# Adjacency built 64 targets at a time from two one-hots of the source, transposed in the same block, and layer-norm rows read from PSUM

### Which function is being tuned?

```python
src = jnp.concatenate([_s, _d, _loop])
dst = jnp.concatenate([_d, _s, _loop])
_o = jnp.argsort(dst, stable=True)
src, dst = src[_o], dst[_o]
...
agg = jax.ops.segment_sum(h[src], dst, num_segments=N)              # layer 0
...
summed = jax.ops.segment_sum(h[src], dst, num_segments=n)           # layer 3
cnt = jax.ops.segment_sum(jnp.ones((src.shape[0],), h.dtype), dst, num_segments=n)
mean = summed / jnp.maximum(cnt, 1.0)[:, None]
...
return (x - m) * jax.lax.rsqrt(v + eps) * g + b                     # added to x, at three places
```

### What does the change do?

Sources are written as a high part (0 to 15) and a low part (0 to 127). A window is 64 targets; a one-hot of 1024 columns stands for target in the window and high part, one of 128 for the low part, and their product has sources' low parts on the partitions, that is, the transposed matrix. ScalarE writes it in place with reordered columns. TensorE transposes each finished block of 128 targets within the same loop, ScalarE's eviction also sums its rows, and the stores are issued from the loop. Tiles are taken in groups of two, through two halves of four slots that a register chooses. Per window, VectorE subtracts a constant from the keys of all edges. Range, start and number of a window's groups stand packed in one word. In the added norms, ScalarE first copies the rows of scale and bias to PSUM, from where VectorE reads them. The range stage has 32 columns instead of 16 and computes key and low part.

```diff
         self.small_top = self.hots[:, :, :, :].rearrange("p a t e -> p (a t e)").bitcast(F32).rearrange(
             "p (t e) -> p t e", t=T)
-        self.table = self.hots[0:1, :, :, :].rearrange("p a t e -> p (a t e)").bitcast(I32)[:, 0:3 * T].rearrange(
-            "p (a b) -> p a b", a=3)
+        self.table = self.hots[0:1, :, :, :].rearrange("p a t e -> p (a t e)").bitcast(I32)[:, 0:N // 64]
...
     order = [(0, 0), (0, 1), (1, 0), (0, 2), (1, 1), (0, 3), (1, 2), (1, 3)]
+    gain_bank, bias_bank = k.bank[0], k.bank[1]
     with nc.Block() as block:
+        @block.scalar
+        def _(act):
+            act.activation(gain_bank, gain, ACT.Copy).then_inc(k.hi.sem, 1)
+            act.activation(bias_bank, bias, ACT.Copy).then_inc(k.hi.sem, 1)
         @block.vector
         def _(dve):
+            dve.wait_ge(k.hi.sem, k.hi.count(2))
             with dve.Fori(0, LOOPS) as i:
                 for s, j in order:
                     t = tile_of(i, j)
...
                     if s == 0:
                         dve.wait_ge(k.lo.sem, i * RING + k.lo.count(j + 1))
-                        ins = dve.scalar_tensor_tensor(y, src[:, t, :], k.meanvar[:, t, 0:1], gain, ALU.subtract,
-                                                       ALU.mult)
+                        ins = dve.scalar_tensor_tensor(y, src[:, t, :], k.meanvar[:, t, 0:1], gain_bank,
+                                                       ALU.subtract, ALU.mult)
                     else:
                         dve.wait_ge(k.step.sem, i * (2 * RING) + k.step.count(1 + order.index((0, j))))
-                        ins = dve.scalar_tensor_tensor(y, y, k.rstd[:, bass.ds(t, 1)], bias, ALU.mult, ALU.add)
+                        ins = dve.scalar_tensor_tensor(y, y, k.rstd[:, bass.ds(t, 1)], bias_bank, ALU.mult, ALU.add)
                     ins.then_inc(k.step.sem, 1)
...
-    done(k, step=2 * T, lo=T)
+    done(k, step=2 * T, lo=T, hi=2)
...
-TAKEN = 4
+TAKEN = 2
 GROUPS = TILES // TAKEN
+WINDOW = 64
+WINDOWS = N // WINDOW
+SLOTS = 2 * TAKEN
...
+            do(dve.tensor_scalar(high, src_f, 1.0 / P, -127.0 / 256.0, ALU.mult, ALU.add))
+            do(dve.tensor_scalar(high, high, MAGIC, MAGIC, ALU.add, ALU.subtract))
+            do(dve.scalar_tensor_tensor(low, high, -float(P), src_f, ALU.mult, ALU.add))
+            do(dve.tensor_scalar(high, high, float(WINDOW * T), None, ALU.add))
+            do(dve.scalar_tensor_tensor(key, dst_f, float(T), high, ALU.mult, ALU.add))
...
+            do(dve.tensor_scalar(row[:, 1, :], row[:, 1, :], 65536.0, None, ALU.mult))
+            do(dve.scalar_tensor_tensor(row[:, 0, :], row[:, 0, :], 256.0, row[:, 2, :], ALU.mult, ALU.add))
+            do(dve.tensor_copy(whole, row[:, 0:2, :]))
+            do(dve.tensor_tensor(table, whole[:, 0, :], whole[:, 1, :], ALU.bitwise_or))
...
-def adjacency_stage(k, dst_f, src_f, table, a):
-    nc = k.nc
-    hot_src = k.big[3][:, 0:TAKEN * N // 2].bitcast(BF16).rearrange("p (s n) -> p s n", s=TAKEN)
-    hot_dst = k.kv[:, 0, 0, :, :]
+def adjacency_stage(k, key, low, table, at):
+    nc, ins = k.nc, k.ins
+    free = k.big[3]
+    hot_key = free[:, 0:SLOTS * WINDOW * T // 2].bitcast(BF16).rearrange("p (s n) -> p s n", s=SLOTS)
+    hot_low = k.kv[:, 0, 0, :, :]
+    rows = free[:, T * D // 2:T * D].bitcast(BF16).rearrange("p (s n) -> p s n", s=4)[:, 0:2, :]
+    parts = k.small[:, 0:NC, :]
+    pairs_of_tiles = T // 2
+    def window_range(eng, b):
+        word = eng.value_load(table[0:1, bass.ds(b, 1)], min_val=0,
+                              max_val=WINDOWS * GROUPS * 65536 + (GROUPS - 1) * 256 + GROUPS)
+        before, first, groups = word // 65536, word // 256 % 256, word % 256
+        return before, first, groups
     with nc.Block() as block:
...
         @block.sync
         def _(sp):
...
+            start_copies(k, sp, [(k.x[:, :, :], ins["x"].rearrange("(t p) d -> p t d", p=P))])
+            with sp.Fori(0, pairs_of_tiles) as i:
+                sp.wait_ge(k.valued.sem, i * 4 + k.valued.count(RING + 4))
+                sp.dma_start(ins["at_dram"][:, :, bass.ts(i, 2 * P)].rearrange("s p n -> p s n"),
+                             at[:, :, bass.ts(i, 2 * P)]).then_inc(k.aux2.sem, 16)
+                for h in range(2):
+                    b = i * 2 + h
+                    sp.wait_ge(k.lo.sem, b * NC + k.lo.count(RING + NC))
+                    sp.dma_start(ins["a_dram"][bass.ds(b, 1), :, :].rearrange("a p n -> p (a n)"),
+                                 rows[:, h, :]).then_inc(k.ring[h].sem, 16)
+            for h in range(2):
+                sp.wait_ge(k.ring[h].sem, k.ring[h].count(16 + 16 * pairs_of_tiles))
+            sp.wait_ge(k.aux2.sem, k.aux2.count(16 * pairs_of_tiles))
+            sp.wait_ge(k.loaded.sem, k.loaded.count(16))
         @block.vector
         def _(dve):
...
+            dve.sem_inc(k.hot_used.sem, SLOTS)
+            dve.sem_inc(k.hot_ready.sem, 1)
+            with dve.Fori(0, WINDOWS) as b:
+                before, first, groups = window_range(dve, b)
+                dve.wait_ge(k.hot_ready.sem, before * (2 * TAKEN) + 1)
+                dve.tensor_scalar(key, key, -float(WINDOW * T), None, ALU.add).then_inc(k.step.sem, 1)
+                dve.wait_ge(k.step.sem, b + k.step.count(1))
+                dve.nop(nofuse=True)
+                with dve.Fori(before, before + groups) as q:
                     group = nc.s_assert_within(q + first - before, 0, GROUPS - 1, skip_runtime_bounds_check_because=(
...
+                        "q runs over as many groups as the window's range has, and the range lies within all groups"))
                     for s in range(TAKEN):
                         e = group * TAKEN + s
+                        slot = q % 2 * TAKEN + s
                         dve.wait_ge(k.hot_used.sem, q * TAKEN + (s + 1))
...
+                        dve.tensor_scalar(hot_low[:, bass.ds(slot, 1), :].rearrange("p a n -> p (a n)"),
+                                          k.iota[:, 0:P], low[:, bass.ds(e, 1)], None,
                                           ALU.is_equal).then_inc(k.hot_ready.sem, 1)
...
+                        dve.tensor_scalar(hot_key[:, bass.ds(slot, 1), :].rearrange("p a n -> p (a n)"),
+                                          k.iota[:, 0:WINDOW * T], key[:, bass.ds(e, 1)], None,
                                           ALU.is_equal).then_inc(k.hot_ready.sem, 1)
+            dve.wait_ge(k.lo.sem, k.lo.count(RING + NC * T))
+            dve.tensor_reduce(k.rdegree[:, :], parts.rearrange("p c t -> p t c"), AX.X, ALU.add
+                              ).then_inc(k.astep.sem, 1)
+            dve.wait_ge(k.astep.sem, k.astep.count(1))
+            dve.tensor_scalar(k.rdegree[:, :], k.rdegree[:, :], 1.0, None, ALU.max).then_inc(k.astep.sem, 1)
+            dve.wait_ge(k.astep.sem, k.astep.count(2))
+            dve.reciprocal(k.rdegree[:, :], k.rdegree[:, :]).then_inc(k.astep.sem, 1)
         @block.tensor
         def _(pe):
...
+            def window(b, v):
+                before, _, groups = window_range(pe, b)
+                pe.wait_ge(k.valued.sem, b + k.valued.count(RING - 1))
+                for c in range(2):
+                    pe.matmul(k.bank[2 * v + c], k.zeros[:, 0:P], k.zeros[:, :], start=True, stop=False,
+                              skip_group_check=True)
+                with pe.Fori(before, before + groups) as q:
+                    for s in range(TAKEN):
+                        slot = q % 2 * TAKEN + s
+                        pe.wait_ge(k.hot_ready.sem, q * (2 * TAKEN) + (2 * s + 3))
+                        for c in range(2):
+                            m = pe.matmul(k.bank[2 * v + c],
+                                          hot_low[:, bass.ds(slot, 1), :].rearrange("p a n -> p (a n)"),
+                                          hot_key[:, bass.ds(slot, 1), c * CH:(c + 1) * CH].rearrange(
+                                              "p a n -> p (a n)"), start=False, stop=False, skip_group_check=True)
+                        m.then_inc(k.hot_used.sem, 1)
+                pe.matmul(k.bank[2 * v + 1], k.zeros[:, 0:P], k.zeros[:, :], start=False, stop=True,
+                          skip_group_check=True).then_inc(k.full.sem, 1)
+            def turned(b):
+                pe.wait_ge(k.valued.sem, b * 2 + k.valued.count(RING + 2))
+                for c in range(NC):
+                    pe.wait_ge(k.lo.sem, b * NC + k.lo.count(c + 1))
+                    for d in range(4):
+                        last = pe.matmul(k.bank[RING + c][:, d * P:(d + 1) * P], at[:, 4 * c + d, bass.ts(b, P)],
+                                         k.ident[:, :], start=True, stop=True)
+                    last.then_inc(k.turned.sem, 1)
+            for v in range(4):
+                window(v, v % 2)
+            turned(0)
+            with pe.Fori(1, pairs_of_tiles) as i:
                 for h in range(2):
...
+                    for v in range(2):
```

(126 more changed lines are left out.)

### What did one profiled run look like?

One profiled execution on the slowest core, in us unless ns is written; L12 is line 12 of the kernel. 1 busy time (PEld: TensorE's weight loads), 2 busy tenths in 40 slices (PEclk: granted clock), 3 DMA queues, 4 the chain that ended last, 5 costly groups with the idle time before them and its releaser, 6 DMA issues. The chain is left out here.

```text
span 6598.6 us, 111430 instructions
## 1 busy us (share of the span) xinstructions
PE 5353.5 (81%) x32296; PEld 2827.7 (43%) x32297; DVE 4118.6 (62%) x6558; ACT 1942.5 (29%) x3376; POOL 1785.2 (27%) x1402
## 2 busy tenths in 40 slices
PE   8979499987897879977787997386879876948898
PEld 3444244443342246643234665243435663423343
DVE  7864811344347978884797888765373676463665
ACT  0142111122120058852005885111231442210221
POOL 0013112000024347743434774100313410220110
PEclk9978699988999989998998999687889997968999
DMA  1030121111113135411313541103020001201101
GB/s 37 0 151 32 43 65 45 53 51 57 45 68 102 41 87 117 104 39 68 108 42 84 120 104 39 39 34 107 25 84 15 0 0 67 83 11 57 38 18 35
DMA packets 364160, 382.24 MB, mean 58 GB/s; under 512 B 197776, under 2 KB 262992, under 8 KB 363008
## 3 DMA queue, kind: packets, MB, share of 16 engines
q1 hardware_dynamic: 364032, 380.69, 19.7%
HBM read 292.35 MB, written 79.89 MB: 56 GB/s over the span
## 5 line engine op out<-in xcount | busy, mean ns | idle before, releaser
L313 PE MATMUL banks<-weights,store 128*128 128x512 bf16 (+3 forms) x7080 | 1414.3, 356 | 162.7 <-PEq L740 49.9
L313 PE MATMUL banks<-store 128*128 128x512 bf16 (+3 forms) x5344 | 1043.4, 345 | 223.2 <-DVE moments L2683 115.5
L525 POOL TENSOR_TENSOR store<-tmp,store 128x512 f32 (+2 forms) x412 | 466.1, 1135 | 2408.0 <-ACT store L501 1687.5
L313 PE MATMUL banks<-store,weights 128*128 (+1 forms) x4368 | 986.2, 388 | 140.5 <-PEq L3036 78.4
L313 PEld LDWEIGHTS banks<-weights,store 128*128 (+1 forms) x7080 | 687.4, 101 | 872.1 <-issue 246.1
L313 PEld LDWEIGHTS banks<-store 128*128 128x128 bf16 (+2 forms) x5344 | 439.6, 98 | 802.1 <-DVE moments L2683 239.3
L2934 ACT ACTIVATE banks<-banks 128x512 f32<-128x512 f32 x1024 | 594.1, 584 | 515.6 <-PE banks L2890 514.1
L313 PEld LDWEIGHTS banks<-store,weights 128*128 128x128 bf16 x4368 | 432.9, 100 | 694.0 <-issue 183.1
L2683 DVE CUSTOM_DVE_ANT_0 store<-banks,store 128x2048 bf16<-128x2048 f32 x256 | 574.8, 2289 | 51.4 <-PE banks L313 18.4
L631 PE MATMUL banks<-identf,tmp 128*128 128x128 f32 x1220 | 254.6, 352 | 380.6 <-DVE tmp L775 172.3
L2828 POOL TENSOR_TENSOR store<-store 128x512 bf16<-128x512 f32 x384 | 439.3, 1157 | 254.8 <-ACT store L2945 254.8
(11 more groups left out here) (367 smaller groups left out, 7123.6 us busy)
## 6 DMA issues: line engine op xcount, KB each, us to landing
store<-k_dram SPq DMA_DIRECT2D x192, 256.0 KB
store<-at_dram SPq DMA_DIRECT2D x80, 512.0 KB, 5.3
store<-xn_dram SPq DMA_DIRECT2D x9, 4096.0 KB
xn_dram<-tmp SPq DMA_DIRECT2D x128, 256.0 KB, 2.0
store<-v_dram SPq DMA_DIRECT2D x64, 512.0 KB
store<-a_dram SPq DMA_DIRECT2D x48, 512.0 KB, 4.7
store<-q_dram SPq DMA_DIRECT2D x96, 128.0 KB, 2.9
store<-q_dram SPq DMA_DIRECT2D x192, 64.0 KB
```

The source lines that it names most:

```text
L313: last = pe.matmul(out, stationary, moving, start=start and n == 0, stop=stop and n == len(pairs) - 1, skip_group_check=True)
L525: pool.tensor_tensor(lo, shaped(k.tmp[0:rows_out, j, 0:cols_out]), hi, ALU.subtract).then_inc(k.lo.sem, 1)
```

### What were the times without the change?

| what | value |
|---|---|
| time, median of 3 runs (lowest to highest) | 6600.12 us (6594.44 to 6601.70) |
| the profiled execution: its time; its span | 6600.64 us; 6598.6 us |
| busy in the span: TensorE, VectorE, ScalarE, GpSimd | 81%, 62%, 29%, 27% |
| 29 to 345 us (adjacency): TensorE busy, VectorE busy, granted TensorE clock | 309.87 us, 275.95 us, 1.00 |
| 345 to 400 us (transposes, stores): the same; moved by DMA | 40.17 us, 41.38 us, 0.52; 305 GB/s |
| first of the added norms, first VectorE instruction to the next block's TensorE | 783.60 to 822.01 us |
| its second VectorE instruction (L755), shortest and longest | 736 ns, 1755 ns |

### Faster or slower?

New time over old: 0.9978, so close to no change.

The changed kernel takes 6584.75 us (12 runs, 6576.55 to 6592.72) against 6600.15 us (12 runs): a ratio of 0.9978, 95% interval 0.9969 to 0.9987. It is 15 us faster, where about 110 us were forecast. The profiled execution took 6585.37 us, with a span of 6583.5 us.

The account below looks back on a forecast made before the run. VectorE was to pace the adjacency: 33 + 187 + 80 + 12 = 312 us to the first norm, 82 us earlier. With 33 us from the norms the saving was 115 us, shaded for register work: 6490 us, 6440 to 6535.

Parts of the forecast that it names:

- Fewer columns, cheaper instructions: Adjacency loop: large one-hot about 0.48 us at 1024 columns, TensorE 0.44 us a tile, VectorE setting the pace at 0.56 us.
- 334 tiles of 128 edges at 0.56 us each, 187 us: Adjacency loop: about as many tiles as before with half the columns, each about 0.56 us on VectorE, 187 us in all.
- register work in the shorter loop: Adjacency loop: the reason given for shading the summed saving of 115 us; no separate size stated.
- 32 window entries at 2.5 us, 80 us: Adjacency loop: 32 entries instead of 16, one register load for three, a subtraction waiting on both sides; 2.5 us each.
- Transposes and stores under the loop, with a tail of 12 us behind it: End of the graph part: transposes, evictions and stores hidden under the adjacency loop, leaving a tail of some 12 us.
- The added norms, 33 us from reading scale and bias out of PSUM: Three added norms: with a PSUM operand about 24 us plus 2 us of copies, 11 us off each, 33 in all.
- The rival, TensorE with gaps at the half clock, 6660 us: Adjacency loop: TensorE drops to half clock, windows about 14 us, 32 of them 450 us, program 6660 us; slower given 0.05.
- start and tail: Graph part: 33 us ahead of the tiles, the range stage growing a little, and some 12 us behind the loop.

### Why was the prediction wrong?

The main cause: the new adjacency loop chooses its slots (the buffers of the one-hots) through registers, and VectorE's sequencer, which handles the register instructions of its stream, works out these addresses at each turn of the loop while VectorE stands idle. 135 turns (167 groups less the 32 that open a window) at 0.62 us make 84 us. With the overlaps that were lost beside it, this ate the gain of halving the one-hots and made the graph part 26.6 us longer. The added norms gave back 38.6 us, and the whole program became 15 us faster.

- **Fewer columns, cheaper instructions.** Forecast: the large one-hot at 0.48 us for 749 ns, two matmuls instead of four per tile, VectorE as the pace. Right: 486 ns, and VectorE's stream set the pace.
- **334 tiles of 128 edges at 0.56 us each, 187 us.** This step failed. It carried the unbroken pace of the old loop, whose slots were fixed, into a loop of two tiles whose slots a register chooses. Measured: 167 groups with 1.30 us of work, 217 us, and 94 us of stands between them, 311 us in all. Of the 94 us, 84 us are the register stands and some 10 us longer waits for TensorE. The work itself is 30 us longer than forecast, for two reasons of about half each. A stand leaves the last one-hot of a group nothing to overlap with. And the first pair of one-hots in a group starts 0.25 us apart, where a pair without slot registers starts 0.17 us apart even behind a stand as long. The prediction did name register work in the shorter loop, and shaded its sum by 5 us for it; stands and lost overlaps cost some 110 us.
- **What shows that it is the registers.** With groups of four and fixed slots, tiles follow at 0.56 us over 46 of 67 turns and the kernel takes 6516.86 us, though it builds 396 tiles instead of 334. The same groups with eight slots by register stand 0.62 us at each turn and take 6547.56 us in their one run. More slots in the changed kernel leave the 0.62 us as it was (6575.73 us, one run), and one more register instruction in VectorE's stream lengthens it to 0.79 us and the kernel by 24 us. So TensorE, which the profile names as the releaser, is not what VectorE stands for, apart from about 10 us that eight slots did remove. The traces also show how the same turn hides or not: with fixed slots its register work begins ahead of the group's last tile (167.4 us, the tile at 167.84), with register slots behind the start of the last one-hot (165.3 us, the one-hot at 165.24). Why the sequencer gets no further ahead there was not tested. Nor was a body of two tiles with more than two fixed slots: with two, the kernel took 6580.33 us, because there the slots did run out.
- **32 window entries at 2.5 us, 80 us.** About right as a sum: 27.0 + 31.9 us of idle time and 9.7 us of subtractions, 69 us. The 2.55 us behind it were read at one block of the old loop and taken for all 16; the view of that line has 34.1 us over 17 waits, 2.0 us each. Part of this term is register work too: with four fixed slots in groups of four, VectorE idles 10.9 us ahead of all 32 subtractions, where the changed kernel has 33.9 us (the 31.9 us and the first).
- **Transposes and stores under the loop, with a tail of 12 us behind it.** Right: 10.7 us from VectorE's last one-hot to the first norm (410.05 to 420.75 us).
- **The added norms, 33 us from reading scale and bias out of PSUM.** The mechanism was right and the size a little low: 13.4 us in each, 38.6 us for all three by the run with only the norms put back. VectorE's instructions went from 1118 and 1244 ns to 742 ns, all between 740 and 748 ns in the whole kernel, while GpSimd added without a break (16 adds in 20.90 us); its adds fell from 1592 to 1267 ns on average. The Trainium skill, in "SBUF — State Buffer", section "Who interferes with whom", has VectorE and GpSimd share one port pair, for which a VectorE operation with both inputs in SBUF and a GpSimd operation that reads SBUF lock each other out. The trace agrees: with one input moved to PSUM, neither engine stretched the other as before.
- **The rival, TensorE with gaps at the half clock, 6660 us.** It did not come. The granted clock was 0.93 to 0.97 on average from 100 to 400 us, with TensorE busy 68 to 70% of the time.

The sum of the misses in the graph part: 124 us on the groups (311 - 187), less 11 us on the entries and 4 us on start and tail, is 109 us: the first norm, which ends this part, was forecast 82 us earlier and came 26.6 us later.

### What carries over to other kernels?

When a loop body is made shorter, price its sequencer as well as its instructions: a register that selected a buffer cost 0.62 us at each turn here, more than either one-hot (0.25 and 0.49 us). Fixed places in a longer body let the same turn hide, even where they round the work up (396 tiles beat 334 by 68 us here); in the short body, with only two slots, they gained 4 us. The length of a stand and the releaser that is named do not tell its cause: with two fixed slots VectorE stood 0.60 us at most turns and did wait for TensorE, with register slots 0.62 us and did not. Adding buffers, and adding one register instruction, separates the two, and so does a look at the sequencer's instructions within the stand. The small constant rows that VectorE read beside GpSimd's work were better off in PSUM.

### What did the hardware show that was not expected?

- Ahead of the small one-hot, single register instructions on VectorE's sequencer lasted 40 to 331 ns in the run with longer slot arithmetic, more than the one-hot of 128 columns (252 ns) at the top.
- The stand was 0.62 us with two or four tiles per turn, and with four or eight slots. One more register instruction for the slot made it 0.79 us.
- From TensorE's first matmul of a group to VectorE's refill of the first slot were 1.10 us, in the run with two fixed slots and in the one with four where TensorE came late. In the first, a register instruction of 334 ns and one of 40 ns lie at the end of this stretch.
